# Weight squares in pairs, bias rows and weight splits moved into other engines' streams, and groups 2 and 3 normalised inside the attention loop

## The edit

The squares of the staged weights: two and two at the end of each batch, and four ahead of the batches, with an earlier load. The projection weights are split by ScalarE (high parts) and VectorE (low parts) in batches 14 to 16. A half's token banks are finished one after the other in the half's last step and evacuated as they come. Groups 2 and 3 are transposed, and their columns made, in rounds 0 and 1 of the loop. ScalarE copies and squares all of the first projection, in three banks; before, VectorE made the copies. VectorE makes all low columns of the first normalisation, from PSUM, in place of GpSimd for groups 1 to 3. GpSimd adds a row's bias when that row's scaled w_out is ready. ScalarE and VectorE split the first shared expert in the loop. The expert weights for the down projection load behind that split. The diff, cut to its core:

```diff
+        def place_of(n, group, j):

             if n == 0:
-                return 4 + (order(0, group) + j) % 4
-            return 6 if group > 0 else j % 2
-
-        def transposed_at_once(n, group):
-            return 4 if n == 0 else 1 if group > 0 else 2
+                return (6 + j // 2, j % 2 * WIDE) if group > 1 else (4 + (order(0, group) + j) % 4, 0)
+            return (6 if group > 0 else j % 2), 0
+
+        def transposed(n, group, j, r):
+
+            bank, col = place_of(n, group, j)
+            return ps[:, bank, col:col + 2 * r].rearrange("p (k n) -> p k n", k=2)
+
+        def head_bank(b, c):
+            return (0, 1, 3)[c % 3] if b == 0 else c % 2
...
             spread_peaks(0, s_tpeak, token_peak, token_peaks, s_tpeakd)
+            for n in range(2, EARLY_PIECES):
+                sp.wait_ge(s_norm, n - 1)
+                sp.dma_start(stage[:, n % 2], gu_flat[:, n * NORM:(n + 1) * NORM]).then_inc(s_stage[n % 2], 16)
             load_x(range(XB + 1), slice(HALF, NX), s_x[2])
...
             sp.wait_ge(s_hhalf, 2 * HT_)
-            sp.wait_ge(s_qkv16, QKV_STEPS)
-            load_gate_up(sh_raw[0], 0, s_shw[0], lambda: sp.wait_ge(s_xnp, 1))
+            sp.wait_ge(s_qkvlow, 2)
+            load_gate_up(sh_raw[0], 0, s_shw[0])
             sp.dma_start(sh_dn_sb[0][:], sh_dn[0]).then_inc(s_shw[0], 16)
+            sp.wait_ge(s_split[0], 2 * ROW_PIECES)
             for e in range(NE):
                 sp.dma_start(ex_dn_sb[:, e], ex_dn[e]).then_inc(s_exd, 16)
...
-            pool.wait_ge(s_qkvup, 1)
-            nc.gpsimd.tensor_scalar(qkv_raw[:], qkv_raw[:], qkv_up[:], 1.0, ALU.mult, ALU.mult).then_inc(s_qkv16, 1)
-            pool.wait_ge(s_qkv16, 1)
-            nc.gpsimd.tensor_copy(qkv16[:, 0], qkv_raw[:, 0]).then_inc(s_qkv16, 1)
-            nc.gpsimd.tensor_copy(qkv16[:, 2], qkv_raw[:, 1]).then_inc(s_qkv16, 1)
-            pool.wait_ge(s_qkv16, 2)
-            nc.gpsimd.tensor_tensor(qkv16[:, 1], qkv_raw[:, 0], qkv16[:, 0], ALU.subtract).then_inc(s_qkv16, 1)
-            pool.wait_ge(s_qkv16, 4)
-            nc.gpsimd.tensor_tensor(qkv16[TAIL:, 2], qkv_raw[TAIL:, 1], qkv16[TAIL:, 2], ALU.subtract).then_inc(s_qkv16, 1)
...
             pool.wait_ge(s_attnw, 16 * 5)
             for g in range(B):
                 pool.wait_ge(s_xn, g + 1)
+                pool.wait_ge(s_wo, 2 * g + 2)
                 for t in tiles_of(g, False):
                     r = tile_rows(t)
                     nc.gpsimd.tensor_tensor(h_res[0:r, t], h_res[0:r, t], bias_sb[0:r, :], ALU.add).then_inc(s_hb, 1)
...
             def half_rows(half):
-                act.wait_ge(s_used, STEPS * (half + 1))
-                for j in evacuated[half]:
+                for n, j in enumerate(evacuated[half]):
+                    if n < HT_ - 1:
+                        act.wait_ge(s_bank, half * (HT_ - 1) + n + 1)
+                    else:
+                        act.wait_ge(s_used, STEPS * (half + 1))
                     nc.scalar.activation(h_res[:, half * HT_ + j, :], ps[:, j, D:2 * D], ACT.Copy, scale=token_down[:]).then_inc(s_hhalf, 1)
...
+            def qkv_high(k):
+                act.wait_ge(s_qkvup, 1)
+                nc.scalar.activation(qkv16[:, 2 * k], qkv_raw[:, k], ACT.Copy, scale=qkv_up[:]).then_inc(s_qkvhigh, 1)
+
+            def first_shared_high(k):
+
+                if k == 0:
+                    act.wait_ge(s_shw[0], 16 * 4)
+                    act.wait_ge(s_up, 1)
+                for p in range(ROW_PIECES):
+                    to = tail(0, p) if k else halves(0, p)[0]
+                    nc.scalar.activation(to, sh_raw[0][:, k, p * PIECE:(p + 1) * PIECE], ACT.Copy, scale=w_up[:]).then_inc(s_shhigh, 1)
+
+            def attention_columns(b, chunks=range(CH)):

                 for c in chunks:
                     act.wait_ge(s_q, b * CH + c + 1)
-                    if copied:
-                        nc.scalar.activation(w_sb[:, bass.ds(b % 2, 1), c], ps[:, c % 2:c % 2 + 1, :], ACT.Copy, scale=qkv_down[:])
-                    nc.scalar.activation(w_sq[:, bass.ds(b % 2, 1), c], ps[:, c % 2:c % 2 + 1, :], ACT.Square, scale=qkv_down[:],
+                    head = ps[:, head_bank(b, c), :]
+                    nc.scalar.activation(w_sb[:, b % 2, c], head, ACT.Copy, scale=qkv_down[:])
+                    nc.scalar.activation(w_sq[:, b % 2, c], head, ACT.Square, scale=qkv_down[:],
                                          accum_out=norm_sq[:, c:c + 1]).then_inc(s_qe, 1)
...
+            for piece in range(EARLY_PIECES // 2):
+                norm_piece(piece)
             sines(1, 2)
             sines(2, 0)
             for t in range(WARM + 1):
                 weight_high(t)
+            for piece in range(EARLY_PIECES // 2, EARLY_PIECES):
+                norm_piece(piece)
             sines(WARM, 1)
             high_features(WARM, 1)
             for trip in range(WARM, 2 * TRIPLES):
@@ -750,40 +750,40 @@
                     sines(trip, 1)
                 if trip == TRIPLES:
                     half_rows(0)
-                piece = 2 * (trip - WARM) + min(max(trip - MORE_FROM, 0), MORE_PIECES)
-                more = MORE_FROM <= trip < MORE_FROM + MORE_PIECES
                 if trip > WARM:
                     high_features(trip, 1)
-                    norm_piece(piece)
                 sines(trip, 2)
-                if more:
-                    norm_piece(piece + 1)
-                if trip == QKV_FROM:
-                    qkv_squares()
                 high_features(trip, 2)
                 if trip == WARM:
                     weight_high(trip + 1)
-                    norm_piece(piece)
                 sines(trip + 1, 0)
-                norm_piece(piece + 1 + more)
+                for n in range(2):
+                    norm_piece(EARLY_PIECES + 2 * (trip - WARM) + n)
+                if trip == QKV_FROM:
+                    qkv_squares()
+                elif trip in (QKV_FROM + 4, QKV_FROM + 5):
+                    qkv_high(trip - QKV_FROM - 4)
             deviations(0, 0)
             deviations(0, 1)
             half_rows(1)
             norm_columns(0, 0)
-            deviations(0, 2)
-            deviations(0, 3)
-            nc.scalar.activation(std[0:1, 0:1], eps_sb[0:1], ACT.Exp)
+            attention_columns(0, [0, 1])
             act.wait_ge(s_qcls, 1)
             by_chunk = ps[:, 2, 0:CH * B].rearrange("p (c b) -> p b c", b=B)
             nc.scalar.activation(w_cls[:], by_chunk, ACT.Copy, scale=qkv_down[:])
             nc.scalar.activation(w_cls_sq[:], by_chunk, ACT.Square, scale=qkv_down[:]).then_inc(s_wcls, 1)
-            for g in range(1, B):
-                attention_columns(0, range(2 * g - 2, 2 * g), False)
-                norm_columns(0, g)
+            norm_columns(0, 1)
+            for g in range(2, B):
+                attention_columns(0, [2 * g - 2, 2 * g - 1])
+                deviations(0, g)
+            nc.scalar.activation(root_[:], eps_sb[:], ACT.Exp)
             exponentials(0)
-            with act.Fori(0, B - 1) as b:
+            for b in range(B - 1):
                 attention_columns(b + 1)
                 exponentials(b + 1)
+                if b + 2 < B:
+                    norm_columns(0, b + 2)
+                    first_shared_high(b)

             for g in range(B - 1):
                 deviations(1, g)
...
+            def qkv_low(k):
+
+                rows = slice(k * TAIL, P)
+                dve.wait_ge(s_qkvhigh, k + 1)
+                nc.vector.scalar_tensor_tensor(out=qkv16[rows, 1 + k], in0=qkv_raw[rows, k], scalar=qkv_up[rows], in1=qkv16[rows, 2 * k],
+                                               op0=ALU.mult, op1=ALU.subtract).then_inc(s_qkvlow, 1)
...
+                if trip == QKV_FROM + 5:
+                    qkv_low(0)
+                if trip == QKV_FROM + 6:
+                    qkv_low(1)
...
+            def low_columns(group):
+
+                for j, t in enumerate(tiles_of(group, False)):
+                    r = tile_rows(t)
+                    dve.wait_ge(s_xnt, order(0, group) + (j | 1 if group > 1 else j) + 1)
+                    nc.vector.scalar_tensor_tensor(out=x16[:, 1, :, columns(t)], in0=transposed(0, group, j, r), scalar=X_UP,
+                                                   in1=x16[:, 0, :, columns(t)], op0=ALU.mult, op1=ALU.subtract).then_inc(s_xl0, 1)
+
+            def first_shared_low(k):
+
+                rows = slice(k * TAIL, P)
+                for p in range(ROW_PIECES):
+                    high, low = (tail(0, p), tail(0, p)) if k else halves(0, p)
+                    dve.wait_ge(s_shhigh, k * ROW_PIECES + p + 1)
+                    nc.vector.scalar_tensor_tensor(out=low[rows], in0=sh_raw[0][rows, k, p * PIECE:(p + 1) * PIECE], scalar=w_up[rows],
+                                                   in1=high[rows], op0=ALU.mult, op1=ALU.subtract).then_inc(s_split[0], 1)
+
+            low_columns(0)
             normalise(0, 1)
```

(155 more changed lines are left out.)

14 lines of the change are left out of this document (1 added, 13 removed).

## The program it belongs to

```python
xb = 2.0 * jnp.pi * xyz[..., None] * freq_bands
feat = jnp.concatenate([jnp.sin(xb), jnp.cos(xb)], axis=-1).reshape(b, n, -1)
h = jnp.einsum('bnf,of->bno', feat, W)                      # tokens
h = jnp.concatenate([cls_tok, h], axis=1)
x = _layernorm(h)
w = (x @ w_qkv).reshape(b, n, heads, -1).transpose(0, 2, 1, 3)
norm = jnp.sqrt(jnp.sum(w * w, axis=2, keepdims=True))      # over the tokens
w_normed = w / jnp.maximum(norm, 1e-12)
Pi = softmax(jnp.sum(w_normed * w_normed, axis=-1) * temp)
Pi_norm = Pi / (jnp.sum(Pi, axis=-1, keepdims=True) + 1e-08)
dots = jnp.einsum('bhn,bhnd->bhd', Pi_norm, w * w)[:, :, None, :]
out = -(w * Pi[..., None]) / (1.0 + dots)
h = h + out @ w_out + b_out
h = h + ffn(_layernorm(h))   # 8 routed experts, top 2, and 2 shared ones
```

## Baseline

| | before |
|---|---|
| median of 3 runs | 883.71 us |
| profiled execution | 885.41 us |
| its span | 883.3 us |
| PE busy | 793.6 us (90%) |
| DVE busy | 532.7 us (60%) |
| ACT busy | 405.4 us (46%) |
| POOL busy | 153.0 us (17%) |

### Profiler output for the unedited kernel

The page is one execution under the profiler, slowest core; times in us unless marked ns, Lnnn a source line. Parts: engine busy times, 40 slices in busy tenths (PEclk is TensorE's granted clock), DMA queues, the critical chain, the costliest instruction groups (busy, mean ns, idle before and its releaser), DMA issues.

```text
span 883.3 us, 14526 instructions
## 1 busy us (share of the span) xinstructions
PE 793.6 (90%) x5344; PEld 615.3 (70%) x5345; DVE 532.7 (60%) x960; ACT 405.4 (46%) x550; POOL 153.0 (17%) x175
## 2 busy tenths in 40 slices
PE   4998988898699669969997889999999999998998
PEld 4988888898699336658764546676767676765666
DVE  6698988898988866776269763333323232322434
ACT  5688878878686633411533552222222222221111
POOL 0000000000400392001401011115411111107600
PEclk9999999999899878977999989999999999998999
DMA  9631111122110900001993004111111111102201
GB/s 354 193 100 54 36 53 31 45 62 75 59 45 16 313 1 1 1 6 45 309 234 79 1 13 121 42 31 42 36 37 37 36 37 36 31 23 78 79 21 34
DMA packets 25749, 62.81 MB, mean 71 GB/s; under 512 B 4556, under 2 KB 13024, under 8 KB 25584
## 3 DMA queue, kind: packets, MB, share of 16 engines
q1 hardware_dynamic: 15296, 42.50, 16.8%
q0 software_dynamic: 4224, 10.58, 4.2%
q10 hardware_dynamic: 6192, 9.24, 2.9%
HBM read 54.69 MB, written 7.61 MB: 71 GB/s over the span
## 4 chain that ended last, share of the span: by engine, by line
PE 58%; DVE 23%; ACT 11%; issue 4%; POOL 2%; DMA 1%; SPq 0%; DVEq 0%; ACTq 0%; POOLq 0%
PE ps L1651 15%; PE ps L1664 9%; PE ps L1539 7%; PE ps L1372 6%; PE ps L1554 5%; PE ps L1487 4%; DVE split L907 4%; PE ps L1390 4%; ACT split L654 3%; PE ps L1658 3%; DVE feat L900 3%; DVE ex L1222 3%; ACT feat L645 3%; ACT ex L814 2%; PE ps L1434 2%
## 5 line engine op out<-in xcount | busy, mean ns | idle before, releaser
L1390 PE MATMUL ps<-w,split 128*128 (+1 forms) x1536 | 131.7, 248 | 22.3 <-DVE split L907 22.2
L1651 PE MATMUL ps<-ex,sx_t 128*128 x600 | 142.6, 379 | 4.8 <-issue 3.7
L1390 PEld LDWEIGHTS ps<-w,split 128*128 128x128 f16 x1536 | 127.2, 98 | 27.5 <-issue 22.9
L1372 PE MATMUL ps<-w_tok_sb,feat 128*128 (+1 forms) x704 | 119.4, 330 | 13.8 <-ACT feat L645 12.7
L1372 PEld LDWEIGHTS ps<-w_tok_sb,feat 128*128 128x128 f32 x704 | 115.8, 193 | 13.6 <-issue 12.4
L1539 PE MATMUL ps<-x,sh 128*128 128x512 f16 (+2 forms) x600 | 118.8, 342 | 0.0
L1296 DVE TENSOR_SCALAR sx_t<-ps 128x256 f16<-128x256 f32 x40 | 17.0, 425 | 152.8 <-PE ps L1644 152.8
L1651 PEld LDWEIGHTS ps<-ex,sx_t 128*128 128x128 f16 x600 | 58.4, 98 | 63.1 <-issue 10.6
L1554 PE MATMUL ps<-sh_dn,sh_h 128*128 128x192 f32 x384 | 75.7, 342 | 17.8 <-DVE sh_h L1229 17.0
L844 ACT COPY hid_t<-ps 128x768 f32<-128x768 f32 x40 | 31.9, 798 | 127.1 <-PE ps L1658 127.1
L907 DVE SCALAR_TENSOR_TENSOR split<-feat,split 128x2048 f16<-128x2048 f32 x32 | 73.1, 2288 | 21.8 <-ACT split L654 21.8
(11 more groups left out here) (215 smaller groups left out, 996.5 us busy)
## 6 DMA issues: line engine op xcount, KB each, us to landing
stage<-gu SPq DMA_DIRECT2D x36, 320.0 KB, 3.0
ex_raw<-gu SPq DMA_DIRECT2D x8, 768.0 KB, 21.2
ex_raw<-gu SPq DMA_DIRECT2D x16, 384.0 KB, 23.3
ex_dn_sb<-ex_dn SPq DMA_DIRECT2D x8, 576.0 KB, 13.5
x_sb<-x_t SPq DMA_DIRECT2D x8, 512.0 KB, 7.6
w_tok_sb<-w_tok ACTq DMA_DIRECT2D x1, 4032.0 KB, 17.6
slots_y<-sy ACTq DMA_DIRECT2D x40, 96.0 KB, 1.6
rows_x<-xn POOLq DMA_DIRECT2D x4, 512.0 KB, 6.7
```

Of the source, the lines that this page charges most:

```text
L1372: ins = mm(ps[:, j, 0:D], feat[slot_][:, which, j * P:(j + 1) * P], flat[:, bass.ds((3 * t + i) * 2 * D + which * D, D)], start=first and ...
L1390: ins = mm(ps[:, j, D:2 * D], split[i - 1][:, low, which, j * P:(j + 1) * P], weights(w_low, which), start=False, stop=last and which == 1 ...
L1651: ins = mm(ps[:, 3 * n + q, :], sx_t[n][:, x, k], ex16[:, bass.ds(e * SPLIT + at_, PIECE)], start=m == 0, stop=m == 4)
```

## Forecast, written ahead of the run

No engine is full in first-half batches, where a VectorE-ScalarE chain sets the pace; the rest is bound by TensorE. Sum: 883.7 - 5 - 6 - 6 - 1 - 9 + 3 = 860 us, range 850 to 872.

## Timing with the edit

Run time went down by 3.2%.

| | before | after |
|---|---|---|
| median | 883.85 us (4 runs, 882.23 to 884.12) | 854.67 us (4 runs, 853.39 to 857.11) |
| ratio, 95% interval | | 0.9677 (0.9651 to 0.9703) |
| span of the profiled execution | 883.3 us | 852.1 us |
| PE, DVE, ACT, POOL busy | 793.6, 532.7, 405.4, 153.0 us | 783.6, 529.0, 411.4, 116.4 us |
| mean granted TensorE clock | 0.961 | 0.978 |

A forecast was written before the change was run, and what follows sets the result against it.

The forecast's parts named there:

- Squares in the first half: Six first-half token batches: with the squares behind the next batch's first sine, they come to about 13.9 us, 5 us gone.
- Batches 10 to 17: Second-half batches: 10 to 13 near 13.3 us, 6 us gone; batch 14's GpSimd splits moved, 6 us; about 1 us lost.
- The second square of a batch: Token batches: from batch 12 a second square, 0.72 us, stands on the chain, and the batch takes 14.88 us.
- Evacuating bank by bank: Ends of both halves of the token batches: evacuating the banks one by one gives 2 us.
- To the loop: Behind the batches: the first attention product loses its 4.93 us bias wait, groups 2 and 3 leave: about 9 us gone.
- The loop: Attention loop: two sets of transposes for TensorE and more VectorE work beside the output products, plus 3 us.
- The rest "moves along": All remaining work: bound by TensorE, it moves along, with no term in the sum.
- The strongest way to a slower kernel: VectorE falls 8 us a round behind output products, paired squares delay the next sine: 890 us; slower given 0.04.

## Looking back

### Why the prediction was right, and where its sizes were off

The prediction was 860 us with a range of 850 to 872; 854.7 us was measured. The direction and most of the places hold. The sizes did not, and that the time fell in the range is in part luck: of the 24 us forecast, the token batches gave 4 us less than their share, and the loop and what follows it 11 us more. The largest miss is the loop, forecast to grow by 3 us, which became 4.1 us shorter.

The main cause of the gain is that ScalarE's weight squares left the chain of waits of the token batches. With the squares alone back in their old places the kernel after takes 867.2 us, 12.6 us more, and its trace differs in the batches, which then end at 283.6 us in place of 270.5, and nowhere else by more than 0.3 us. In the chain a square stood between ScalarE's high part of one feature step and its sine for the next; VectorE waited for that sine's high part, so that the square made each first-half batch 0.72 us longer (14.69 against 13.97 us). Behind the next batch's first sine ScalarE had 2.5 us of idle time, and there the squares cost nothing: with both of them in it ScalarE still idles for 1.75 us.

- Squares in the first half: predicted 5 us for six batches. They went from 14.69 to 13.97 us, which is 4.3 us. The first of them begins 1.0 us later in the kernel after, but traces of the same code differ there by as much (59.3 to 60.7 us), so that a cost of the four early squares is not shown.
- Batches 10 to 17 (of 0 to 17): predicted 6 us for the squares and 6 us for the end of GpSimd's split of the projection weights, less 1 us. From batch 10 to the end of the batches 121.0 us became 110.6, 10.4 us. The sum is near, but the reason given for the second 6 us failed: that TensorE's wait of 6.78 us beside GpSimd's split would be won when it went. With the weights' split moved alone the kernel before became about 1 us faster (883.65 us), which is not clear of noise, though the wait fell to 1.97 us. By the trace the old stall let the other engines catch up: VectorE had made the next phases and then made both low parts of the batch without a gap, and behind the stall TensorE went on at its own 13.15 us a batch and never waited. Without the stall it waited for the chain again in the last two batches. On top of the moved squares, which shorten the chain, the same edit was worth 5.7 us (the batches ended at 270.1 in place of 275.8 us). Nor did the batches come down to 13.3 us: they took 13.0 to 14.2 us, and most of the longer ones are those in which VectorE has added work (two low parts, which put 0.93 and 1.02 us on the chain, the scales, the copies for the attention).
- The second square of a batch was read as standing in the chain from batch 12; the trace has it from batch 11. This changes no term.
- Evacuating bank by bank: predicted 2 us, and nothing of it is seen. At the change of halves it gave 0.1 us (16.5 to 16.4 us from one half's chain to the next). At the end the first transposes begin 2.5 us behind the last matmul, and so they do in a kernel with the moved squares, the moved weight split and the late bias, but without this evacuation. From the last matmul to the first projection 6.3 us became 5.0, but this lies behind the first transposes, where other work was moved too. The evacuation was not tried by itself.
- To the loop: predicted 9 us, measured 9.2. With GpSimd's bias rows alone put off until a row's scaled w_out is ready, the first attention product started 5.2 us earlier and the kernel took 879.0 us. The three edits together (squares, weight split, late bias) gave 864.7 us. Of the 9.7 us between the trace of that kernel and of the kernel after, 6.6 lie on the way to the loop. With GpSimd's split of the first shared expert put back 3.9 of these remain: they come from groups 2 and 3 (the last two rows of the input) made later, from ScalarE's making all of the copies and from the low columns leaving GpSimd, which were not separated. Beside GpSimd's low columns two of VectorE's normalisations had taken 2.35 and 2.55 us, against 1.25 us for the same operations alone.
- The loop: predicted plus 3 us, measured minus 4.1. This is the step that failed most. The second and third round did stay as long as they were, 44.0 us, with transposes of 1.1 and 2.0 us added in the first and second round, since VectorE's added work fitted beside the output products. The first round fell from 26.0 to 22.0 us, which the prediction left out: in it GpSimd had been splitting the first shared expert beside VectorE, whose product of two SBUF tiles took 1.02 us in place of 0.69. With that split back on GpSimd the kernel takes 859.4 us, 4.8 us more, of which the traces show 2.6 us in the first round and 2.7 us ahead of it (the batches, which are the same code, happened to end 1.3 us earlier). The Trainium skill, page "SBUF — State Buffer", section "Who interferes with whom", says that a VectorE instruction with two SBUF inputs contends with a GpSimd instruction that reads SBUF. The runs agree: 1,033 against 692 ns for the operation with two SBUF inputs, and no difference (685 and 690 ns) for the one with an input in PSUM. The runs show it for operations with one tile in SBUF too: four normalising operations took 2.88 us beside the split and 1.25 us without, a cast 1.23 and 0.43 us. The rest of the 4.1 us was gone already with the three edits together, whose first round takes 24.4 us; what in them shortened it was not separated.
- The rest "moves along": it did, but was 4.9 us shorter. Its instructions are the same, and what differs is the granted clock after waits. This was not forecast, and no run separates what decides it.
- The strongest way to a slower kernel, VectorE behind by 8 us a round and the squares in pairs holding up the next sine, did not come: VectorE's additions began 0.7 us behind the output products in the first round and 0.1 us in the second, and ScalarE still waited for VectorE before that sine.

### What to carry to other kernels

Take work off the chain of waits by asking where its engine idles until another engine delivers: the same squares cost 0.7 us a batch in one place of ScalarE's stream and nothing a few operations later. A gain on a chain is not the length of a wait: a stall that is removed brings only what the rest of the stream cannot work off behind it, so look at whether the batches behind a stall run at the full engine's pace or at the chain's. GpSimd work off the critical path is not free where VectorE works from SBUF beside it: products of two SBUF tiles took about 1.5 times as long here, and the normalising operations about twice as long.

### What the runs showed of the hardware that was not expected

The TensorE clock after the same wait is not the same. In the last part of the kernel, which the change leaves alone, TensorE waits for VectorE's hidden values for 3.29 us before and for 3.23 us after. The timelines there, first of before and then of after:

```profile
805.98 2.93 PE L1554 MATMUL ps<-sh_dn,sh_h 128*128 128x192 f32 x8 [3.29 <-DVE sh_h L1229]
808.70 3.80 PE L1539 MATMUL ps<-x,sh 128*128 128x512 f16 x10
```

```profile
777.57 1.57 PE L1575 MATMUL ps<-sh_dn,sh_h 128*128 128x192 f32 x8 [3.23 <-DVE sh_h L1248]
778.97 2.32 PE L1560 MATMUL ps<-x,sh 128*128 128x512 f16 x10
```

The 8 matmuls behind the wait take 2.93 against 1.57 us, and the 10 behind them 3.80 against 2.32 us: before, they ran mostly at the lower of the two clocks (1.2 GHz; the mean granted clock of these 6.4 us is 0.55), after, at 2.4 GHz (1.00). That is 2.8 of the 4.9 us of this stretch. The Trainium skill, page "TensorE: Matmul & The Clock Gate", section "What's actually happening", says that activity releases the throttle; in the rows above the lower clock does stand behind a wait, but a wait of 3.2 to 3.3 us came out both ways. The variants bear this out: behind the same wait the 8 matmuls took 2.93 us with the squares alone moved (3.22 us of wait), 2.92 us with the weights' split alone (3.26), 1.89 us with the late bias alone (3.21), and 1.57 us with the three edits together (3.22) and in both variants of the kernel after (3.24). In the traces of before, of the squares alone and of the weights' split alone this last part took 465.7 to 465.8 us; with the late bias 463.3, with the three edits 461.6, and in the kernel after and its two variants 460.9 to 461.2 us. So some 2 to 5 us of a difference between such kernels lie in work that is equal in both, and an experiment is read from its stretch and not from its time alone. The start differs as well: the same code ahead of the batches reached the first of them at 59.3 us in one trace and at 60.7 in another.
